# Cross-attention and mixture of experts on one core: the order of SyncE's loads and register reads, and the places of the plan's pieces

### Which function is being tuned?

```python
def _expert(x, Wg, Wu, Wd):
    return jax.nn.silu(x @ Wg.T) * (x @ Wu.T) @ Wd.T
shared = _expert(x, Wg_s, Wu_s, Wd_s)
logits = jnp.einsum('bsh,eh->bse', x, Wr) + rb
probs = jax.nn.sigmoid(logits)
scores, idx = jax.lax.top_k(probs, TOP_K)          # TOP_K = 2, 8 experts
cw = (jax.nn.one_hot(idx, E_ROUTED, dtype=x.dtype) * scores[..., None]).sum(-2)
out = shared
for e in range(E_ROUTED):
    out = out + cw[..., e:e + 1] * _expert(x, Wg[e], Wu[e], Wd[e])
...
x = x + _L0_xattn_ref(_layernorm(x, axis=-1), ctx_1024, ctx_1024, mask, gamma, beta)
x = x + _L0_ffn_ref(_layernorm(x, axis=-1), Wg_s, Wu_s, Wd_s, Wg, Wu, Wd, Wr, rb)
```

### Which lines change?

SyncE issues two weight loads ahead of the first token tiles in place of eight, and then tile and weights in turn; the wait for the shared down weights gets a semaphore of its own. From step 23 (STEPS - R) on, SyncE reads one send count after each step's two loads; before, it read all sixteen after the last load. On VectorE the pieces of the second and third plan are spread over steps 0 to 9 in place of 0 to 15, and the four additions of the shared part come after steps 11, 13, 15 and 17 in place of 14, 17, 20 and 23.

```diff
-ADDS = (14, 17, 20, 23)
+ADDS = (11, 13, 15, 17)
...
-            sp.dma_start(w_down[:, E * I:], w_dn[:, E * I:]).then_inc(wd_in, 16)
+            sp.dma_start(w_down[:, E * I:], w_dn[:, E * I:]).then_inc(ws_down_in, 16)
             sp.dma_start(w_down[:, 0:E * I], w_dn[:, 0:E * I]).then_inc(wd_in, 16)
...
             sp.wait_ge(plan_ready, 1)
             e = numbers(0)
-            for u in range(U):
+            firsts = registers(row_i[0:1, 0:U], TABLE - P)
+            for u in range(2):
                 load_weights(u, e[u])
-            firsts = registers(row_i[0:1, 0:U], TABLE - P)
             sp.wait_ge(table_written[0], 16 * K * TILES[0])
-            for u in range(U):
+            for u in range(2):
                 load(u, firsts[u])
+            for u in range(2, U):
+                load(u, firsts[u])
+                load_weights(u, e[u])
...
+            times = []
             for s in range(U, STEPS):
...
                 load(s, firsts[s % U])
                 load_weights(s, e[s % U])
-            sp.wait_ge(ends_ready, 1)
-            times = [sp.value_load(ends_i[0:1, u:u + 1], min_val=16, max_val=16 * len(range(u, STEPS, R))) for u in range(R)]
+                if s == STEPS - R:
+                    sp.wait_ge(ends_ready, 1)
+                if s >= STEPS - R:
+                    u = s - (STEPS - R)
+                    times.append(sp.value_load(ends_i[0:1, u:u + 1], min_val=16, max_val=16 * len(range(u, STEPS, R))))
...
             for s in range(STEPS + 1):
                 if s == 0:
                     plan_tiles(1)
-                if s == 1:
                     plan_experts(1)
-                if s == 2:
-                    plan_rows(1)
-                if s == 3:
-                    plan_left(1)
                 if s >= 1:
                     multiply(s - 1)
+                if s == 1:
+                    plan_rows(1)
+                    plan_left(1)
+                if s == 2:
+                    plan_took(1)
+                    plan_done(1)
+                    order_counts()
+                if s == 3:
+                    order_rest()
+                    order_sums()
                 if s == 4:
-                    plan_took(1)
+                    order_ends()
+                    order_passed()
                 if s == 5:
-                    plan_done(1)
+                    order_hops()
                 if s == 6:
-                    order_counts()
-                    order_rest()
+                    order_numbers()
                 if s == 7:
-                    order_sums()
+                    order_hopped()
                 if s == 8:
-                    order_ends()
+                    order_experts()
+                    order_rows()
                 if s == 9:
-                    order_passed()
-                if s == 10:
-                    order_hops()
-                if s == 11:
-                    order_numbers()
-                if s == 12:
-                    order_hopped()
-                    order_experts()
-                if s == 13:
-                    order_rows()
-                if s == 15:
                     plan_ends()
...
             def shared_down(b):
                 pe.wait_ge(a_d, IC * (b + 1))
                 if b == 0:
-                    pe.wait_ge(wd_in, 16)
+                    pe.wait_ge(ws_down_in, 16)
...
                 if s == 2:
-                    pe.wait_ge(wd_in, 32)
+                    pe.wait_ge(wd_in, 16)
```

More of the change, by code:

```diff
@@ L231, in bass_xattn_moe @@
         we_in = [sem(f"we_in{u}") for u in range(U)]
-        c_in, small_in, ws_in, wd_in = sem("c_in"), sem("small_in"), sem("ws_in"), sem("wd_in")
+        c_in, small_in, ws_in, ws_down_in, wd_in = (sem(n) for n in ("c_in", "small_in", "ws_in", "ws_down_in", "wd_in"))
         zeroed, const_ready, iotas, const_f = sem("zeroed"), sem("const_ready"), sem("iotas"), sem("const_f")
```

### Where does the old version spend its time?

How to read it: one execution, slowest core, us unless ns; L and a number is a source line. 1 busy time by engine, 2 the same in 40 slices (tenths; PEclk the granted TensorE clock), 3 DMA queues, 4 the chain that set the end, 5 groups by cost and what they waited for, 6 DMA issues and landing times.

```text
span 139.8 us, 3273 instructions
## 1 busy us (share of the span) xinstructions
PE 116.5 (83%) x865; PEld 101.4 (73%) x865; DVE 72.6 (52%) x327; ACT 69.0 (49%) x220; POOL 93.7 (67%) x120
## 2 busy tenths in 40 slices
PE   6859999989889999985899999868999999994000
PEld 6749899848545495555799999748999999993000
DVE  1388599973948739615344555541443232231572
ACT  3215646189586662330566565534665656663000
POOL 4099489659888777877787778787667576667100
PEclk9999999999999999999999999999999999999655
DMA  3799920212113131899649971599899899216894
GB/s 82 210 332 371 380 64 0 75 37 62 58 41 118 41 112 58 238 335 332 190 123 269 342 268 60 162 281 304 282 328 332 259 318 319 73 40 226 244 353 152
DMA packets 22290, 27.52 MB, mean 197 GB/s; under 512 B 3218, under 2 KB 13330, under 8 KB 22146
## 3 DMA queue, kind: packets, MB, share of 16 engines
q1 hardware_dynamic: 19282, 21.40, 49.2%
q0 software_dynamic: 2272, 4.72, 9.6%
q10 hardware_dynamic: 720, 1.21, 2.4%
HBM read 19.42 MB, written 6.85 MB: 188 GB/s over the span
## 4 chain that ended last, share of the span: by engine, by line
POOL 27%; PE 24%; issue 17%; DMA 16%; DVE 7%; SPq 6%; ACT 2%; POOLq 0%; ACTq 0%
POOL results L484 16%; PE bank_O L1198 10%; PE bank_X L1217 5%; DMA xT<-in_xT 5%; POOL table L422 5%; DMA xt<-table 4%; DMA got<-results 4%; DMA results<-rows,xt 3%; SPq L311 2%; POOL r L410 2%; POOL r L406 2%; PE bank_O L1047 1%; PE bank_L L1191 1%; PE bank_X L1113 1%; PE bank_O L1120 1%
## 5 line engine op out<-in xcount | busy, mean ns | idle before, releaser
L1198 PE MATMUL bank_O<-hTt,w_step 128*128 128x128 f32 x312 | 41.3, 275 | 0.0
L422 POOL DMA_INDIRECT table<-rows,slot x32 | 31.4, 982 | 10.6 <-issue 8.7
L1198 PEld LDWEIGHTS bank_O<-hTt,w_step 128*128 128x128 f32 x312 | 37.9, 192 | 0.1
L949 DVE TENSOR_TENSOR xs<-sgT,bank_O 128x256 f32<-128x256 f32 x39 | 16.4, 421 | 37.6 <-PE bank_O L1198 25.4
L484 POOL DMA_INDIRECT results<-rows,xt x23 | 22.0, 957 | 10.7 <-ACT rows L614 10.1
L1217 PE MATMUL bank_X<-w_down,xs 128*128 x156 | 24.0, 277 | 0.9 <-DVE xs L949 0.9
L1217 PEld LDWEIGHTS bank_X<-w_down,xs 128*128 128x128 f32 x156 | 20.5, 192 | 1.2 <-issue 1.2
L484 POOL DMA_INDIRECT results<-hT,xt x16 | 16.1, 1008 | 4.9 <-issue 3.4
L1102 PE MATMUL bank_O<-hT,w_own 128*128 128x512 f32 x30 | 15.2, 615 | 1.4 <-ACT sgT L550 0.8
L607 ACT ACTIVATE sgT<-bank_O 128x256 f32<-128x256 f32 x39 | 14.9, 383 | 1.9 <-PE bank_O L1198 0.7
L614 ACT ACTIVATE rows<-bank_X,xt 128x128 f32<-128x128 f32 x23 | 8.5, 368 | 11.8 <-PE bank_X L1217 11.8
(11 more groups left out here) (156 smaller groups left out, 178.9 us busy)
## 6 DMA issues: line engine op xcount, KB each, us to landing
w_step<-in_w_up SPq DMA_DIRECT2D x39, 256.0 KB, 5.0
xt<-table SPq DMA_DIRECT2D x39, 66.0 KB, 4.5
got<-results SPq DMA_DIRECT2D x8, 256.0 KB, 4.8
xs<-in_x SPq DMA_DIRECT2D x4, 256.0 KB, 5.4
w_down<-in_w_dn SPq DMA_DIRECT2D x1, 1024.0 KB, 8.0
rows<-rows SPq DMA_DIRECT2D x4, 256.0 KB, 2.7
xT<-in_xT SPq DMA_DIRECT2D x3, 256.0 KB, 5.9
out<-xb ACTq DMA_DIRECT2D x3, 256.0 KB, 3.1
```

The lines of the kernel that those rows point to most:

```text
L422: pool.indirect_dma_start(out=table, out_offset=bass.IndirectOffsetOnAxis(ap=slot[:, b, k, j:j + 1], axis=0), in_=rows[:, b, k, j, :], in_ ...
L949: dve.tensor_tensor(aT[s % 4], sg[s % 2], bW[s % 2][:, 0:I], ALU.mult).then_inc(ea_d, 1)
L1198: ins = pe.matmul(to[:, c * P:(c + 1) * P], w_step[s % U][:, first + c * P:first + (c + 1) * P], hTt[s % 2][:], start=True, stop=True)
```

### How long did it take before?

| | |
|---|---|
| time, median of 3 runs | 143.51 us (142.74 to 146.42) |
| the profiled execution | 141.59 us, span 139.8 us |
| TensorE busy, share of the span | 116.5 us, 83% |
| GpSimd busy | 93.7 us, 67% |
| VectorE busy / ScalarE busy | 72.6 us / 69.0 us |
| chain that ended last, largest parts | GpSimd 27%, TensorE 24%, issue 17%, DMA 16% |
| load of w_step (256 KB), median from issue to landing | 5.0 us, 39 of them |
| load of xt (66 KB), the same | 4.5 us, 39 of them |
| gather got<-results (256 KB), the same | 4.8 us, 8 of them |
| first gather issued by SyncE | 125.89 us |

### What did the forecast say?

The prediction took TensorE's run of 39 expert steps (start, pause before step 16, tail) as the bound. It summed -1.5 + 1.6 - 0.4 to near -0.3 us, predicting 143.2 us, range 141.0 to 146.0.

### Did it help?

The kernel now needs 2.0% more time.

The changed kernel takes 145.06 us in the median (143.02 to 146.66, 20 runs), the kernel before 141.94 us in its own 20 (139.91 to 146.42): 3.1 us more. The ratio is 1.0204, with a 95% interval of 1.016 to 1.0247. Ratios here leave disturbed runs out, and the medians don't, so the two differ: by 0.2 per cent here, by up to 1.7 in the experiments with few runs. The profiled execution has a span of 142.0 us, where the one of before has 139.8.

The account below looks back on a forecast made before the run.

Parts of the forecast that it names:

- -1.5 (gain): Expert steps, by step 18: earlier first tile and earlier plan together make TensorE 1.5 us earlier, counted once.
- +1.6 (reads): Late expert steps: count reads of 0.59 us each between SyncE's loads eat up its lead, costing 1.6 us.
- -0.4 (tail): After the last loads: first three batches' gathers issued about 1 us earlier, last gather some tenths sooner; -0.4 us.
- the term for the late steps: Step 36: weights issued at 119.6 us behind 13 reads, TensorE starts at 122.6, so the 1.5 us are given back.
- The landing: Step 36's weight load: estimated to land 3 us after issue, the queue being less full than where the median was 5.0.
- The earlier start: First tile lands about 1.3 us sooner; SyncE's loads from step 16 on start 1.5 us earlier.
- The prediction's own way to slower: Late steps: weights still land after 5 us, TensorE 2 us later per step; 145.5 us; over 2% slower had chance 0.20.
- the earlier plan: Pause before step 16: earlier pieces have the second plan ready in time, so SyncE's 1.5 us wait for it goes.

### Why was the prediction wrong?

**The main cause.** The change makes the kernel slower because SyncE reads a send count between the loads of two steps. A read takes 0.58 us of SyncE's own time, so a step's issues take 1.6 us, and 1.82 with the pause in which SyncE reads the next steps' numbers and with some slow issues, against TensorE's 1.45 per step. With the reads alone moved in the kernel before, the median rose from 142.04 to 146.3 us (3 to 9 us by the interval of the ratio); with the reads alone taken back in the changed kernel it was 140.45 us beside 141.84 of the kernel before. The two parts, +4.3 and -1.4, give +2.9; the change measured +3.1 (145.06 against 141.94). The first part is too uncertain for that agreement to count as more than support.

**What was forecast.** A change of -0.3 us, summed from -1.5 (gain), +1.6 (reads) and -0.4 (tail); measured are +3.1. That 145.06 lies within the stated 141.0 to 146.0 us is luck: the forecast of 143.2 started from a median of three runs, 143.51, and the twenty runs gave 141.94.

**Right: the mechanism and the rate.** The prediction named the reads as the cost, 0.59 us each; the changed kernel has 0.58. It said that SyncE's lead would be eaten up, and it is: the last tile's lead went from 8.9 us to 3.5. It called the wait for row_i one for the second plan; it is the third, for the steps from 16 on, as its argument has it.

**Wrong: the term for the late steps.** The prediction forecast step 36's up products at 122.6 us, the same as before (122.54), and so a cost of 1.6 us that cancels the gain. That term was too small: with the sixteen reads between the loads and not behind them the changed kernel takes 4.6 us more (145.06 against 140.45). In the changed kernel the transpose of step 37 comes at 125.69 and those products right behind it, at 125.86. These 3.3 us come from three things:

- The wrong load was followed. The prediction waited for step 36's weights, but TensorE's program has the transpose of step 37 ahead of the products of step 36. Step 37's tile is issued behind the weights of step 36 and one more read: 121.97 us against 120.59 for those weights, so 1.4 us later, and the transpose itself comes 0.2 us ahead of the products.
- The landing was put at 3 us, an estimate. Step 37's tile took 3.7 us from its issue to its transpose, which waited for it, so 0.7 more; step 36's weights would not have landed in 3 us either, if they took the 3.9 us that are the median of w_step in this trace. From issue to transpose these 66 KB tiles took anything from 1.8 us (step 32) to 3.9 (step 35) where TensorE waited for them in the last steps. The Trainium skill's "DMA: Bandwidth & Descriptors", in "Anatomy of one DMA — SWDGE (gpsimd) path", gives a transfer issued by GpSimd a fixed part of about 2 us that is mostly its completion; these loads are issued by SyncE, and the 1.8 us of step 32's tile lie slightly under it.
- The earlier start was put at -1.5 us, and with it step 36's weights at 119.6; they were issued at 120.59, 1.0 us later. SyncE began step 16 at 87.24 us, 0.33 earlier than before (87.57). In this execution the attention part, which the change doesn't touch, ended 1.4 us later (the last shared matmuls at 64.69 against 63.25), and the scatters and all behind them with it, so single executions mislead here. Over the traces, step 16's first tile was issued at 86.2 to 87.2 us in the five that have the early plan and at 87.5 to 88.4 in the three that have the late one, 1.1 us apart in the mean.

A sum with sizes from the traces comes near. In the changed kernel with the reads taken back, the last tile is issued at 114.72 and used at 122.25, a lead of 7.5 us, of which about 3.3 are needed and 4.2 are spare (3.1 to 3.5 from issue to transpose in the three kernels that used it up). Fifteen reads lie ahead of that tile: 15 x 0.58 = 8.7 us, less the spare 4.2, leaves TensorE 4.5 us late; its last transpose is 5.1 us later in the changed kernel (127.39 against 122.25).

The prediction's own way to slower, 145.5 us from weights that still land after 5 us, met the time but not the path: the weights landed in 3.9 us in the median, and no row of the late steps has TensorE waiting for them; it waits for tiles.

**The cost is not proportional.** With eight of the sixteen reads between the loads and eight behind them, seven lie ahead of the last tile: 4.1 us, within the spare 4.2. The kernel took 141.15 us, 0.7 more than with none between, where half of the loss would be 2 us or more. A lead hides reads until it is gone; that each of them costs its full 0.58 us from then on is worked out from the sum above, since the runs have only none, eight and sixteen reads between the loads.

**The gain was right, and part of it is hidden.** The prediction gave 1.5 us to the earlier start and the earlier plan as one gain, not two. With the reads behind the last load the gain measured 1.4 us (0.6 to 2.1). TensorE's last transpose was 1.6 us earlier than before (122.25 against 123.88), but there SyncE, busy reading, issues the first gather only at 125.64, and the last one at 128.92 right behind the others. Which of the two parts brings how much stays open: alone, each measured within 1% of the kernel before in the medians, with an interval from 0 to 2% slower for the plan's pieces. The traces hint that each brings something: from TensorE's last shared matmuls to its last transpose it is 60.6 us in the kernel before, 59.3 with the earlier plan alone, 58.4 with the new order of the first loads alone, and 58.7 with both and the reads last; these are single executions.

**The tail was under-sized, in the kernel's favour.** The prediction put it at -0.4 us. From the issue of the last result that the final gather waits for (126.18 before, 129.74 changed) to the end of the span it is 13.6 us before and 12.3 after, so -1.3. The first three batches' gathers did not start earlier (126.05 against 125.89), but the last of them was issued 6.0 us ahead of the final one, not 2.1, and the final one took 3.4 us to land, not 5.2. This hides part of what the late steps lose.

### What carries over to other kernels?

An engine that issues loads has a rate of its own. When its work per step passes the consumer's time per step, count how many steps it can lag before the lead (issue to use, less the landing) is gone; work inserted between loads is free within that number and, by the sum above, costs its full time beyond it. Count everything that the engine does, also the pauses in which it reads the addresses of the next steps. A read of a counter by an issuing engine belongs where it waits anyway, or only as often between loads as the lead allows. And for the load that gates a step, follow the consumer's program order: the next step's tile may stand ahead of this step's products.

### What did the runs show of the hardware?

Reading one value from SBUF into a register, checked against its bounds, takes SyncE 0.58 us, with 0.27 us for the load itself; sixteen unrolled reads in a row go no faster, since the kernel before has them 0.59 us apart. Without the check, and several in one call, a value costs less: the seven expert numbers and the seven first rows of steps 32 to 38 take two loads of 0.96 us each in the kernel before, 0.14 us a value. Whether the counts read that way would have fitted between the loads was not run. The Trainium skill's "DMA: Bandwidth & Descriptors", in "Latency and other measured facts", states a floor of about 600 ns for a tensor_load. The whole read comes to about that; the load of one count alone stays well under it, with a median of 0.27 to 0.28 us in every trace here, and the measurement decides.

The issue of a DMA by SyncE is 0.33 us as a rule, but one or more in each of the eight traces took 0.99 to 1.92 us among the loads from step 16 on; what holds it there no run tells apart. Once, where the lead was nearly gone, it made TensorE wait.
